# Top-64 attention: the sum of the misses brought into a row by a transfer, and the general path written as a loop

**Profile.** How to read it: one execution, slowest core, us unless ns; L and a number is a source line. 1 busy time by engine, 2 the same in 40 slices (tenths; PEclk the granted TensorE clock), 3 DMA queues, 4 the chain that set the end, 5 groups by cost and what they waited for, 6 DMA issues and landing times. The chain is left out here.

```text
span 4584.5 us, 55069 instructions
## 1 busy us (share of the span) xinstructions
PE 2907.0 (63%) x14937; PEld 1539.2 (34%) x14937; DVE 3168.9 (69%) x7494; ACT 2256.0 (49%) x5549; POOL 1554.2 (34%) x3715
## 2 busy tenths in 40 slices
PE   3544466666644442666666666667766746999986
PEld 1333222322223330343333333334333422444433
DVE  4667697888977676777777777777775456666624
ACT  1111344342511104777777777777775211555553
POOL 0000173554620003666666666666664000000000
PEclk8767787888877765666666666666667765999987
DMA  1000000000000001000000000000000031222200
GB/s 46 0 0 0 14 0 0 0 0 0 0 0 0 12 22 29 15 15 15 16 17 15 15 15 16 16 16 15 16 15 8 19 68 32 32 33 33 32 1 21
DMA packets 60404, 71.31 MB, mean 16 GB/s; under 512 B 29396, under 2 KB 32788, under 8 KB 59796
## 3 DMA queue, kind: packets, MB, share of 16 engines
q1 hardware_dynamic: 60024, 67.32, 7.0%
HBM read 52.05 MB, written 14.68 MB: 15 GB/s over the span
## 5 line engine op out<-in xcount | busy, mean ns | idle before, releaser
L1985 ACT ACTIVATE unused<-score,point 128x256 uint8<-128x256 f32 (+7 forms) x1152 | 680.7, 593 | 20.2 <-POOL point L1710 19.8
L1996 ACT ACTIVATE pT<-banks 128x512 f32<-128x512 f32 (+3 forms) x768 | 364.4, 476 | 367.8 <-PE banks L1791 367.2
L770 POOL TENSOR_TENSOR gain<-du,b_now 128x1024 f32<-128x1024 f32 x128 | 413.0, 3246 | 215.8 <-DVE state L823 133.7
L922 PE MATMUL banks<-seen,ident 128*128 128x512 f32 x512 | 310.0, 738 | 209.2 <-DVE seen L829 209.2
L1854 DVE TENSOR_SCALAR_CACHE_REDUCE score<-banks 128x256 f32<-128x256 f32 (+3 forms) x992 | 424.9, 450 | 17.3 <-PE banks L1761 15.0
L1722 POOL TENSOR_TENSOR below<-score,pen 128x256 f32<-128x256 f32 (+7 forms) x512 | 420.3, 844 | 37.3 <-DVE pen L1884 25.3
L129 POOL TENSOR_TENSOR rstd<-vare,minus_half 128x8 f32<-128x8 f32 x33 | 54.0, 1637 | 1115.3 <-DVE vare L121 1115.3
L823 DVE TENSOR_TENSOR_SCAN state<-decay,gain 128x1024 f32<-128x1024 f32 x128 | 406.9, 3217 | 24.6 <-POOL gain L770 12.0
L1495 ACT ACTIVATE pT<-banks 128x256 f32<-128x256 f32 (+7 forms) x512 | 324.8, 650 | 195.1 <-PE banks L1404 118.8
L1474 DVE TENSOR_REDUCE best<-banks 128x1 f32<-128x512 f32 (+3 forms) x512 | 289.1, 587 | 177.0 <-PE banks L1376 94.8
L1788 PE MATMUL banks<-qh,kh 86*128 86x512 bf16 (+3 forms) x768 | 325.6, 425 | 128.0 <-ACT rows L2005 93.3
(11 more groups left out here) (326 smaller groups left out, 6491.5 us busy)
## 6 DMA issues: line engine op xcount, KB each, us to landing
qh<-q_parts SPq DMA_DIRECT2D x576, 16.0 KB
kh<-k_parts SPq DMA_DIRECT2D x576, 16.0 KB
qh<-q_parts SPq DMA_DIRECT2D x144, 64.0 KB
kh<-k_parts SPq DMA_DIRECT2D x144, 64.0 KB
q_parts<-qs SPq DMA_DIRECT2D x8, 768.0 KB, 3.8
k_parts<-ks SPq DMA_DIRECT2D x4, 768.0 KB, 7.5
pair_sums<-sums_now SPq DMA_DIRECT2D x64, 36.0 KB, 1.5
sums<-pair_sums SPq DMA_DIRECT2D x1, 2304.0 KB, 9.7
```

What stands on the lines that cost most here:

```text
L770: nc.gpsimd.tensor_tensor(gain[:, c, :], du[:, c, :], b_now[:, slot, :], ALU.mult).then_inc(gain_ready, 1)
L922: last = mm(yp[:, (2 * c + h) * BANK:(2 * c + h + 1) * BANK], k.ident[:], seen[:, c, h * BANK:(h + 1) * BANK], start=False, stop=True, ski ...
L1985: last = nc.scalar.activation(unused[:, at], score[i % BUFFERS][:, at], ACT.Sign, bias=bias[:, r:r + 1], accum_out=signs[:, i % CLASSES, r ...
L1996: nc.scalar.activation(pT[:, pT_at[u]:pT_at[u] + q1 - q0], slot(t)[:, 0:q1 - q0], ACT.Exp, scale=1.0 / SHRINK).then_inc(tile_read, 1)
```

**Old kernel.**

- time, median of 3 (lowest, highest): 4591.41 us (4587.74, 4591.92)
- profiled execution, its own time: 4586.31 us
- its span: 4584.5 us
- VectorE busy over the span: 3168.9 us (69%)
- ScalarE busy over the span: 2256.0 us (49%)
- TensorE busy over the span: 2907.0 us (63%)
- VectorE, 2300 to 2500 us: 148.08 of 200 us
- ScalarE, 2300 to 2500 us: 158.30 of 200 us
- first and last load of the misses into a register: 1823.8 us, 3528.7 us

**Reference program.**

```python
pre = jnp.einsum('bhqd,bhkd->bhqk', q, k) * scale + bias[None]
pre = jnp.where(causal, -jnp.inf, pre)
_, topk_idx = jax.lax.top_k(pre, 64)
sparse_mask = jnp.zeros((B, H, T, T), dtype=bool).at[bi, hi, ti, topk_idx].set(True)
att = jnp.where(causal[None, None] | ~sparse_mask, -jnp.inf, pre)
y = jnp.einsum('bhqk,bhkd->bhqd', jax.nn.softmax(att, axis=-1), v)
```

**Change tried.** The sum of misses is no longer made on TensorE. SyncE waits for `missed_sum`, one number per partition, and copies it by a DMA into a row of 128 numbers on one partition; VectorE adds the row. The check moves from step 8, before the reciprocal for the third trial of the next pair, to step 9, behind that reciprocal and behind one more tile of scores. `take_all`, which was written out for 8 tiles of rows x 8 turns, is now a loop over the 8 turns with the 8 tiles inside it; its other steps work on all tiles at once.

```diff
+            def bring_missed(i):
+                sp.wait_ge(missed_ready, i + 1)
+                sp.dma_start(missed_row[:], missed_sum[:]).then_inc(missed_in_row, 16)
...
                 if alive(s):
                     load_rows(s)
+                if alive(s - 2):
+                    bring_missed(s - 2)
...
-            def missed_of(i):
-
-                t = nat_no["missed", i]
-                pe.wait_ge(missed_ready, i + 1)
-                pe.wait_ge(nat_read, t - 2)
-                mm(nat(t)[0:1, 0:1], ones[:], missed_sum[:], start=True, stop=True).then_inc(nat_in_psum, 1)
-
...
                 for u in range(STEPS):
-                    if u == 9 and alive(s - 2):
-                        missed_of(s - 2)
                     if alive(new):
                         natural(new, u)
...
                 once(v.memset(spare[:], 0.0))
-                for r in range(J):
-                    rest, got = tile(below, r), best[:, r, :]
-                    for turn in range(TOPK // 8):
-                        of = rest if turn else tile(score[i % BUFFERS], r)
-                        once(v.max(got, of))
-                        once(v.match_replace(rest, got, of, NEG))
-
-                    once(v.tensor_scalar(rest, rest, -1e29, NEG, ALU.is_gt, ALU.mult))
-                    once(v.tensor_tensor(tile(score[i % BUFFERS], r), tile(score[i % BUFFERS], r), rest, ALU.add))
+                of = score[i % BUFFERS]
+                once(v.tensor_copy(below[:], of[:]))
+                with dve.Fori(0, TOPK // 8):
+                    once.restart()
+                    for r in range(J):
+                        v.max(best[:, r, :], tile(below, r)).then_inc(repair, 1)
+                    dve.wait_ge(repair, J)
+                    for r in range(J):
+                        v.match_replace(tile(below, r), best[:, r, :], tile(below, r), NEG).then_inc(repair, 1)
+                    dve.wait_ge(repair, 2 * J)
+                once.restart()
+                once(v.tensor_scalar(below[:], below[:], -1e29, NEG, ALU.is_gt, ALU.mult))
+                once(v.tensor_tensor(of[:], of[:], below[:], ALU.add))
                 once(v.memset(kth[:], -3e29))
 
             def check(i):
 
-                t = nat_no["missed", i]
-                dve.wait_ge(nat_in_psum, t + 1)
-                v.tensor_copy(n_missed[:], nat(t)[0:1, 0:1]).then_inc(nat_read, 1)
-                dve.wait_ge(nat_read, t + 1)
+                dve.wait_ge(missed_in_row, 16 * (i + 1))
+                with nc.allow_low_precision(reason="whole numbers up to 1024"):
+                    v.tensor_reduce(n_missed[:], missed_row[:], AX.X, ALU.add).then_inc(n_ready, 1)
+                dve.wait_ge(n_ready, i + 1)
                 misses = dve.value_load(n_missed[0:1, 0:1], min_val=0, max_val=P * J)
                 with dve.If(misses > 0):
                     take_all(i)
...
-                    if u == 8 and alive(old):
-                        check(old)
                     if u == 8 and alive(s - 1):
                         invert(s - 1, 2)
+                    if u == 9 and alive(old):
+                        check(old)
```

More of the change, by code:

```diff
@@ L1586, in attend_topk @@
     missed_sum, n_missed, spare = k.sb("missed_sum", [P, 1]), k.sb("n_missed", [1, 1], mybir.dt.int32), k.sb("spare", [P, 1])
-    loaded, ready = S("loaded"), S("ready")
+    missed_row = k.sb("missed_row", [1, P])
+    loaded, ready, missed_in_row, n_ready = S("loaded"), S("ready"), S("missed_in_row"), S("n_ready")
     parts_loaded = [S("parts_loaded") for _ in range(HELD)]
@@ L1611, in attend_topk @@
         for u in range(STEPS):
-            if u == 9 and alive(s - 2):
-                nat_no["missed", s - 2] = len(nat_no)
             if alive(s + 1):
```

**Estimate beforehand.** The prediction took VectorE to set the pace over the 64 pairs, waiting almost only behind the check and for GpSimd's gap. From 4591 us, 140 + 20 - 64 = 96 us less gave 4495 us, between 4400 and 4600.

**Outcome.** Run time went down by 1.5%.

The changed kernel takes 4521.34 us (median of 4, 4517.27 to 4527.05) against 4591.66 us for the kernel before beside it: ratio 0.9847, interval 0.9835 to 0.9860, about 70 us less. The profiled execution has a span of 4515.5 us against 4584.5 us. All of it lies in the stretch of the 64 pairs: from the first to the last memset behind the check it is 1704.6 us before (1825.3 to 3529.9) and 1634.4 us after (1825.7 to 3460.1).

What follows compares the result with a forecast made beforehand.

Steps and rivals of the forecast that it cites:

- The skip: VectorE's jump over the general path: idle falls from 2.8 to about 0.6 us per pair, 2.2 us x 64 = 140 us less.
- the fetch of code: Behind VectorE's check: the idle 2.8 us per pair was taken for fetching code from behind a long, written-out block.
- The transfer: Misses land 2.5 us after their sum, about 1.5 us covered; VectorE waits 1.0 us more per pair, 64 us.
- the sum of the row: On VectorE, adding the transferred row costs what the cast did, 0.14 us.
- TensorE's release: TensorE no longer waits for the sum, so ScalarE's signs and GpSimd's gap come sooner: 20 us of 90.3 us counted.
- The sum: Net over the 64 pairs: 140 + 20 - 64 = 96 us less, so 4495 us.
- The slower side: Taken branch costs the same whatever it skips, transfer's wait on top: 4591 + 64 = 4655 us; slower by over 0.2%: chance 0.15.

**Why the prediction was right, and where its terms missed.**

**The main cause** of the 70 us is that VectorE's skip over the general path, which never runs, got shorter: 176.4 us of idle time behind the check, from its read of the misses to the next memset, over the 64 pairs became 76.9 us. With the loop alone the kernel takes 4537.7 us (ratio 0.9864); with the transfer and the sum alone it is slower than before (4632.8 us, 1.0077). The changed kernel with its loop partly written out, which takes 4522.2 us, took 4674.4 us when 193 memsets that never run were added to what is skipped.

**The skip** was predicted to give back 140 us, by 2.8 us per pair before and 0.6 us after. It gave 99.5 us. The 2.8 us was right (176.4 / 64); the term that was mis-sized is the 0.6 us left, for which no row stood, and which no run shows: it measured 1.20 us in the changed kernel. The trace of the kernel before had it already. Its mean is one of two kinds, 22 skips of about 1.25 us and 42 of about 3.5 us, and 1.25 us is about what a short skip still costs; making the 42 long ones short gives 42 x 2.24 = 94 us. The slot that the prediction read, with 3.68 us, was of the long kind, and the next one is short.

**That it is the fetch of code** was assumed, and is shown by two things. One is the counts: with 29 and 77 instructions to skip no skip is long, with 129 (77 and 52 memsets) 21 of 64, with 149 42 or 44, with 270 all 64. The blocks are 0.3, 0.85, 1.3, 1.7 and 2.4 packets of 8 KB long, and the counts are about what comes of code in such packets with no more than one ahead. The other is the records of the code packets: in each of the 42 long skips of the kernel before, one of them starts 1.6 to 2.1 us into the idle time, and VectorE goes on about 1.4 us after it has ended. The Trainium skill, Runtime: NRT & Kernel Launch, section Instruction fetch mechanics, says that the sequencer fetches ahead in sequence only, and that a taken branch to code outside the two blocks held must wait for a fetch. The runs agree in kind. By the blocks of 16 KiB that this section of the Trainium skill gives, a skip of 13.6 KB would not leave two blocks; here the packets are of 8 KB and such a skip was long in 42 of 64 cases, so the measurement decides.

**The transfer** was predicted to cost 64 us by a landing about 2.5 us behind the sum of the misses, 1.5 us of it covered. The wait measured 35.1 us, and the sum of the row, predicted to cost what the cast did, 8 us more; the transfer lands 1.9 us after its issue. In the slot at 2313 us the row's sum starts 2.56 us behind the end of the sum of the misses, so the 2.5 us was right there; the 1.5 us covered was too small, since the reciprocal ahead of the check itself waits for the gap (0.81 us in that slot), and 2.3 us were covered there.

**TensorE's release** from its wait for the misses was counted with 20 us, without a working. It is worth more: with nothing but TensorE's wait for the misses put back, the changed kernel went from 4521.3 to 4566.5 us, 45 us. In the two traces it hardly shows (the wait for the gap fell by 10.8 us), since the shorter skip alone would have raised this wait by 52 us, to 205.6 us; the release took that back. So the shorter skip and the release support each other: without the release 115 us less behind the check brought 62 us, and with it 157 us more behind the check cost 157 us. In the changed kernel this release about pays for the transfer that makes it possible, which costs 38 us with TensorE still waiting: the loop alone and the whole change can't be told apart by their intervals (0.9848 to 0.9881 and 0.9835 to 0.9860). In the traces the stretch of the 64 pairs, from the first check to the last, is 15 us shorter with the whole change (1634.4 against 1649.1 us).

**The sum** was 96 us, and 70 us came. Step by step, by the differences of the ratios: the loop alone brought 62 us where 140 were predicted (25 of these were never there, since 115 us left VectorE's idle time, and 53 went into new waits); the transfer in place of the product, with TensorE still waiting, cost 38 us where 64 were predicted (0.9864 to 0.9947); the release brought 46 us where 20 were (0.9947 to 0.9847). 62 - 38 + 46 = 70. By the stretch of the pairs in one trace of each the steps are 56, 25 and 39 us, so their sizes are known to some 10 us. The 25 us are 50 us more waiting for the sum to arrive, 16 us more behind the check and 8 us for the longer sum, less 37 us for the gap and 13 us for TensorE's scores. The nearness of the total is in part luck: the skip was overestimated, the transfer too, and the release underestimated, and the errors partly cancelled. The range, up to 4600 us, was wide enough to hold the time before as well.

**The slower side**, a branch that costs the same whatever it skips, is refuted: with nothing else changed, 77, 129 and 270 instructions to skip took 76.4, 129.6 and 233.8 us over 64 skips. The transfer and the sum without a shorter skip are slower than before (4632.8 us), by 35 us and not by the 64 us of that case: the wait for the transfer came to 37 us.

**What to carry to other kernels.**

Code that never runs costs time where an engine must jump over it: keep a rare path inside a loop, short enough to stay close to the code in hand, and look at the idle times behind a branch one by one, since their mean hides two kinds. A shorter path on the engine that sets the pace brings its full length only if no other engine is held in order by the same result; check who else waits for it. Splitting a change in two and putting back one wait showed more than both traces of the whole.

**What the runs showed of the hardware.**

- A skip costs VectorE about 1.25 us or less, or about 3.5 us, and the number of long ones follows the skipped bytes in units of 8 KB packets: 0 below one packet, 21 of 64 at 1.3, 42 and 44 at 1.7, 64 at 2.4. Every one of the 171 long skips has a code packet that starts 1.4 to 2.1 us into it.
- A `match_replace` takes 128 bytes of code, a memset 64: 24 `match_replace` and 24 other instructions more in each of 64 pairs are 36 packets of 8 KB, and the page counts 36 more (221 against 185).
- Skipped code is still brought in while it is near: 273, 221 and 185 packets for 149, 77 and 29 instructions. Of the far one it isn't all: 193 memsets more are 12.4 KB per pair, 96 packets, but only 74 more came (295).
- The short skip itself is not small and has two sizes, about 0.91 and 1.2 to 1.3 us, of which the load of the register takes 0.31 us. With the loop alone 55 of 64 were of 0.91 us (61.1 us in all), in the changed kernel 4 (76.9 us), in the kernel before none. In the changed kernel a code packet starts about 1.8 us behind the start of the idle time for 59 of the 60 longer ones and for none of the 4 shorter. What decides between the two was not tried; the cast in place of the row's sum isn't it alone, since the kernel before has the cast too. The rest of a short skip is not taken apart.
